# Outs of the first attention turned by transposes, and the last batch of the second attention in four score banks

## The diff under test

In the first attention the outs are turned by `transpose` instead of a matmul with a cut identity, so each half lands in 128 columns of ps_v, and the views for the reciprocal and the divide read them in that layout. The copy of the second half of outs stands ahead of the exponent of place 9 instead of behind it. In the second attention the last batch (the step in which no next batch is projected) computes the scores of all four groups first, groups 2 and 3 into the two projection banks, and its odd groups are mixed in ps_f instead of ps_mix. The buffer product is gone (curve is written in place), and the down weights of the shared experts are loaded during the middle block into a place of their own.

```diff
-                used = keep.identity[:, :].rearrange("p (q c) -> p q c", c=32)[:, :, 0:2 * BESIDE]
                 for half in range(2):
-                    column = (HEADS0 * half + HEADS0 // 2 * part) * BESIDE
-                    mm = pe.matmul(ps_v[:, column:column + HEADS0 // 2 * BESIDE].rearrange("p (q c) -> p q c", q=4),
-                                   outs[:, part, half * P:(half + 1) * P], used, start=True, stop=True)
+                    column = N0 * half + P * part
+                    mm = pe.transpose(ps_v[:, column:column + P], outs[:, part, half * P:(half + 1) * P], keep.identity[:, :])
                 mm.then_inc(outs_t, 1)
...
             def turned_outs():
-                return ps_v[:, 0:2 * HEADS0 * (HD0 + 1)].rearrange("p (m h c) -> p m h c", m=2, h=HEADS0)
+
+                return ps_v[:, :].rearrange("p (g c) -> p g c", c=32)[:, :, 0:2 * BESIDE].rearrange("p g (k c) -> p g k c", k=2)
+
+            def by_turned(tile):
+                return tile.rearrange("p m (g k) -> p (m g) k", k=2)
...
-                dve.reciprocal(sums_inv[:, :, :], turned_outs()[:, :, :, HD0]).then_inc(mixed_step, 1)
+                dve.reciprocal(by_turned(sums_inv[:, :, :]), turned_outs()[:, :, :, HD0]).then_inc(mixed_step, 1)
...
-                dve.tensor_tensor(mixed[:, :, :, :], turned_outs()[:, :, :, 0:HD0],
-                                  sums_inv[:, :, :].unsqueeze(3).broadcast_to([P, 2, HEADS0, HD0]),
+                dve.tensor_tensor(mixed[:, :, :, :].rearrange("p m (g k) d -> p (m g) k d", k=2), turned_outs()[:, :, :, 0:HD0],
+                                  by_turned(sums_inv[:, :, :]).unsqueeze(3).broadcast_to([P, HEADS0, 2, HD0]),
...
+                    if fourth is not None and v == 9:
+                        outs_out(fourth, 1)
                     b, u = unit_of(v, third, fourth)
                     if b is not None:
                         exponent(b, u)
                     if fourth is not None and v == 1:
                         outs_out(fourth, 0)
-                    if fourth is not None and v == 9:
-                        outs_out(fourth, 1)
...
+        def score_bank(b, g):
+            return ps_proj[g % 2] if b == NB - 1 and g >= 2 else ps_score[g % 2]
+
+        def mix_bank(b, g):
+            return ps_f if b == NB - 1 and g % 2 else ps_mix
...
+                    sp.dma_start(keep.shared_down[0:HEAD, 0, :], w.down_e[EXPERTS, 0:HEAD, :]).then_inc(shared_in, 16)
...
-                after(pe, probs_ready, GROUPS * b + g - 1)
+                if b == NB - 1 and g >= 2:
+                    pe.wait_ge(normed_ready, NP * NB)
+                else:
+                    after(pe, probs_ready, GROUPS * b + g - 1)
...
-                after(pe, out_read, n)
+                if b == NB - 1 and g:
+                    pe.wait_ge(out_read, n - 1)
+                    pe.wait_ge(f_done, NB)
+                else:
+                    after(pe, out_read, n)
...
                 if second is not None:
-                    score(second, 0)
+                    for g in range(GROUPS if first is None else 1):
+                        score(second, g)
...
-                    if second is not None and g + 1 < GROUPS:
+                    if second is not None and first is not None and g + 1 < GROUPS:
                         score(second, g + 1)
...
-                dve.scalar_tensor_tensor(product[:, k % 2, :], curve[:, k % 2, :], 1.0, ps_f[:, 0:PIECE],
+                dve.scalar_tensor_tensor(curve[:, k % 2, :], curve[:, k % 2, :], 1.0, ps_f[:, 0:PIECE],
...
-                after(act, hidden_ready, 2 * (PIECES * b + k) - 3)
+                after(act, hidden_ready, 2 * (PIECES * b + k) - 2)
```

More of the change, by code:

```diff
@@ L806, in middle_layers @@
         curve = sb("curve", [P, 2, PIECE])
-        product = sb("product", [P, 2, PIECE])
         hidden = sb("hidden", [P, F0])
@@ L907, in _ @@
                     sp.dma_start(keep.shared_gu[:, :, :, :], w.gu[EXPERTS:].rearrange("e (k p) n -> p e k n", p=P)).then_inc(shared_in, 16)
+                    sp.dma_start(keep.shared_down[0:HEAD, 0, :], w.down_e[EXPERTS, 0:HEAD, :]).then_inc(shared_in, 16)
+                    sp.dma_start(keep.shared_down[:, 1:3, :],
+                                 w.down_e[EXPERTS:].rearrange("e f n -> (e f) n")[HEAD:, :].rearrange("(k p) n -> p k n", p=P)).then_inc(shared_in, 16)
                 elif b >= 4 and b % 2 == 0 and b // 2 - 2 < EXPERTS // GROUP_E:
@@ L1003, in score @@
                     pe.wait_ge(turned_read, NP * (b + 1))
-                after(pe, probs_ready, GROUPS * b + g - 1)
+                if b == NB - 1 and g >= 2:
+                    pe.wait_ge(normed_ready, NP * NB)
+                else:
+                    after(pe, probs_ready, GROUPS * b + g - 1)
                 for h in range(SHARE):
-                    mm = pe.matmul(ps_score[g % 2][:, h * P:(h + 1) * P], q_t[:, b % 2, g, h * P:(h + 1) * P], k_t[:, b % 2, g, :],
+                    mm = pe.matmul(score_bank(b, g)[:, h * P:(h + 1) * P], q_t[:, b % 2, g, h * P:(h + 1) * P], k_t[:, b % 2, g, :],
                                    start=True, stop=True)
@@ L1012, in turn_weights @@
                 pe.wait_ge(weights_ready, n + 1)
-                after(pe, out_read, n)
+                if b == NB - 1 and g:
[3 more added lines that the diff above has]
+                    after(pe, out_read, n)
                 for h in range(SHARE):
-                    mm = pe.transpose(ps_mix[:, h * P:(h + 1) * P], probs[:, g % 2, h, :], keep.identity[:, :])
+                    mm = pe.transpose(mix_bank(b, g)[:, h * P:(h + 1) * P], probs[:, g % 2, h, :], keep.identity[:, :])
                 mm.then_inc(w_turned, 1)
@@ L1021, in mix @@
                 pe.wait_ge(w_t_ready, n + 1)
-                pe.matmul(ps_mix[:, :], values[:, b % 2, g * P:(g + 1) * P], weights_t[:, g % 2, :],
+                pe.matmul(mix_bank(b, g)[:, :], values[:, b % 2, g * P:(g + 1) * P], weights_t[:, g % 2, :],
                           start=True, stop=True).then_inc(out_ready, 1)
@@ L1120, in hide @@
                 dve.wait_ge(hidden_ready, 2 * (PIECES * b + k) + 1)
-                dve.scalar_tensor_tensor(hidden[:, k * PIECE:(k + 1) * PIECE], product[:, k % 2, :], gate_scale[:, b % 2, 0:1],
+                dve.scalar_tensor_tensor(hidden[:, k * PIECE:(k + 1) * PIECE], curve[:, k % 2, :], gate_scale[:, b % 2, 0:1],
                                          ps_f[:, PIECE:2 * PIECE], ALU.mult, ALU.mult).then_inc(hidden_ready, 1)
@@ L1174, in top @@
                 after(dve, probs_ready, n - 1)
-                dve.tensor_reduce(bias[:, g % 2, :], ps_score[g % 2][:, :].rearrange("p (h m) -> p h m", h=SHARE), AX, ALU.max,
+                dve.tensor_reduce(bias[:, g % 2, :], score_bank(b, g)[:, :].rearrange("p (h m) -> p h m", h=SHARE), AX, ALU.max,
                                   negate=True).then_inc(bias_ready, 1)
@@ L1193, in weights_out @@
                 after(dve, out_ready, n - 1)
-                dve.tensor_copy(weights_t[:, g % 2, :], ps_mix[:, :]).then_inc(w_t_ready, 1)
+                dve.tensor_copy(weights_t[:, g % 2, :], mix_bank(b, g)[:, :]).then_inc(w_t_ready, 1)
             def step(i):
@@ L1342, in exponents @@
                 for h in range(SHARE):
-                    op = act.activation(probs[:, g % 2, h, :], ps_score[g % 2][:, h * P:(h + 1) * P], ACT.Exp,
+                    op = act.activation(probs[:, g % 2, h, :], score_bank(b, g)[:, h * P:(h + 1) * P], ACT.Exp,
                                         bias=bias[:, g % 2, h:h + 1], accum_out=sums[:, g % 2, h:h + 1])
@@ L1379, in step @@
                         after(act, merged, n - 1)
-                        act.activation(out_t[:, g % 2], ps_mix[:, :].rearrange("p (h n) -> p h n", h=SHARE), ACT.Copy).then_inc(out_read, 1)
+                        act.activation(out_t[:, g % 2], mix_bank(second, g)[:, :].rearrange("p (h n) -> p h n", h=SHARE), ACT.Copy).then_inc(out_read, 1)
                     if third is not None and g == 0:
@@ L1552, in _ @@
         def _(sp):
-            sp.dma_start(keep.shared_down[0:HEAD, 0, :], w.down_e[EXPERTS, 0:HEAD, :]).then_inc(shared_in, 16)
-            sp.dma_start(keep.shared_down[:, 1:3, :],
-                         w.down_e[EXPERTS:].rearrange("e f n -> (e f) n")[HEAD:, :].rearrange("(k p) n -> p k n", p=P)).then_inc(shared_in, 16)
             for e in range(EXPERTS):
@@ L1586, in _ @@
         def _(pe):
-            pe.wait_ge(shared_in, 16)
+            pe.wait_ge(shared_in, 3 * 16)
             job_experts = {}
@@ L1658, in _ @@
                         after(pe, y_read, y - 1)
-                    if j == 0:
-                        pe.wait_ge(shared_in, 3 * 16)
                     parts = parts_of(j)
@@ L1921, in build @@
             keep.w_down = ctx.enter_context(nc.sbuf_tensor("w_down", [FH, EXPERTS, 2, D], F32, side="right"))
+            keep.shared_down = ctx.enter_context(nc.sbuf_tensor("shared_down", [P, 3, D], F32, side="right"))
```

(1 more changed line is left out.)

## The program it belongs to

```python
# first attention
scores = jnp.einsum('bdhn,bdhm->bhnm', q, k) / np.float32(np.sqrt(HD))
prob = jax.nn.softmax(scores, axis=-1)
x = jnp.einsum('bhnm,bdhm->bdhn', prob, v)
out = jnp.einsum('oi,bin->bon', Wm, x.reshape(b, d_model, n)) + bm[None, :, None]
...
# second attention
scores = jnp.einsum('bqhd,bkhd->bhqk', q, k) * scale
probs = jax.nn.softmax(scores, axis=-1)
out = jnp.einsum('bhqk,bkhd->bqhd', probs, v)
...
x = x + jnp.tanh(g_xattn[0]) * _L0_xattn_ref(_layernorm(x, axis=-1), ctx_2048, ctx_2048, ...)
x = x + jnp.tanh(g_ffn[0]) * _L0_ffn_ref(_layernorm(x, axis=-1), ...)
x = x + jnp.tanh(g_xattn[1]) * _L1_xattn_ref(_layernorm(x, axis=-1), ctx_2048, ...)
x = x + jnp.tanh(g_ffn[1]) * _L1_ffn_ref(_layernorm(x, axis=-1), ...)
```

## Baseline

| what | value |
|---|---|
| median of 3 runs | 1398.08 us (1395.77 to 1399.24) |
| profiled execution: its time / its span | 1399.35 us / 1397.5 us |
| mean granted TensorE clock | 0.971 |
| PE busy, share of the span | 1235.9 us, 88% |
| DVE busy | 827.4 us, 59% |
| ACT busy | 637.4 us, 46% |
| POOL busy | 625.2 us, 45% |
| PE busy from 156 to 327 us (first attention) | 154.08 of 171 us |
| DVE busy from 156 to 327 us | 127.52 of 171 us |
| PE busy from 940 to 985 us (end of the second attention) | 33.97 of 45 us |

### Its profile

How to read it: one execution, slowest core, us unless ns; L and a number is a source line. 1 busy time by engine, 2 the same in 40 slices (tenths; PEclk the granted TensorE clock), 3 DMA queues, 4 the chain that set the end, 5 groups by cost and what they waited for, 6 DMA issues and landing times. The chain is left out here.

```text
span 1397.5 us, 25202 instructions
## 1 busy us (share of the span) xinstructions
PE 1235.9 (88%) x7160; PEld 787.1 (56%) x7160; DVE 827.4 (59%) x2197; ACT 637.4 (46%) x1769; POOL 625.2 (45%) x717
## 2 busy tenths in 40 slices
PE   2699989984579999999999999997899999999998
PEld 1244444431256566666666566665677777777775
DVE  6788888862356666667666666664444343333345
ACT  2166666672255454555555555443333333333332
POOL 4334444421243345545544445443316566565651
PEclk9999999996599999999999999998999999999999
DMA  8335444413998011020200000001846666666667
GB/s 301 96 101 117 106 103 109 103 33 93 352 351 249 5 50 49 29 65 29 66 24 25 25 29 29 25 25 41 292 136 107 107 105 108 104 108 105 107 96 199
DMA packets 140842, 146.91 MB, mean 105 GB/s; under 512 B 13544, under 2 KB 132936, under 8 KB 140456
## 3 DMA queue, kind: packets, MB, share of 16 engines
q1 hardware_dynamic: 116648, 114.74, 29.0%
q0 software_dynamic: 24064, 30.57, 12.9%
HBM read 68.70 MB, written 76.16 MB: 104 GB/s over the span
## 5 line engine op out<-in xcount | busy, mean ns | idle before, releaser
L1845 POOL DMA_INDIRECT token_sums<-h_results,h_rows x128 | 197.4, 1542 | 158.8 <-DVE h_results L1824 80.0
L526 ACT ACTIVATE probs<-ps_prob 128x512 f32<-128x512 f32 x256 | 148.9, 597 | 87.4 <-PE ps_prob L294 85.4
L449 DVE TENSOR_REDUCE top<-ps_score 128x2 f32<-128x512 f32 x256 | 169.1, 684 | 16.8 <-PE ps_score L294 14.7
L1673 PE MATMUL h_ps_gu<-w_gu,h_x_t 128*128 x512 | 173.0, 460 | 0.1
L1686 ACT ACTIVATE h_act_gate<-h_ps_gu 128x176 f32<-128x176 f32 x160 | 50.8, 318 | 253.9 <-PE h_ps_gu L1673 253.9
L1807 DVE TENSOR_TENSOR h_h<-h_ps_gu,h_act_gate 128x176 f32<-128x176 f32 x160 | 54.6, 341 | 151.7 <-ACT h_act_gate L1686 145.4
L1663 PE MATMUL h_ps_y<-w_down,h_h_t 88*128 x512 | 134.5, 385 | 0.0
L977 PE MATMUL g_ps_proj<-w_q,g_x_t 128*128 128x512 f32 x256 | 122.3, 600 | 9.6 <-ACT g_values L1360 9.6
L1032 PE MATMUL g_ps_x<-w_o,g_out_t 128*128 128x256 f32 x512 | 122.4, 382 | 0.7 <-ACT g_out_t L1380 0.7
L1343 ACT ACTIVATE g_probs<-g_ps_score,g_bias 128x128 f32<-128x128 f32 x256 | 90.8, 376 | 62.9 <-DVE g_bias L1175 62.9
L769 POOL DMA_INDIRECT expert_rows<-r_xn,r_send_row x96 | 99.5, 1036 | 39.1 <-issue 23.6
(11 more groups left out here) (221 smaller groups left out, 2496.6 us busy)
## 6 DMA issues: line engine op xcount, KB each, us to landing
expert_rows<-empty SPq DMA_DIRECT2D x3, 6800.0 KB, 44.8
h_rows<-expert_rows SPq DMA_DIRECT2D x128, 136.0 KB, 2.5
stack_scratch<-parts SPq DMA_DIRECT2D x192, 64.0 KB, 2.0
w_gu<-in_d_gu SPq DMA_DIRECT2D x32, 352.0 KB
q_stack<-stack_scratch SPq DMA_DIRECT2D x32, 192.0 KB, 3.3
k_stack<-stack_scratch SPq DMA_DIRECT2D x32, 192.0 KB, 4.4
expert_rows<-empty SPq DMA_DIRECT2D x1, 5848.0 KB, 24.7
w_down<-in_d_down SPq DMA_DIRECT2D x8, 704.0 KB
```

Source lines behind the costliest of these rows:

```text
L449: dve.tensor_reduce(top[:, b % 2, half, j, 2 * couple:2 * couple + 2], ps_score[j][:, :].rearrange("p (k n) -> p k n", k=2), AX, ALU.max). ...
L526: act.activation(probs[:, couple % 2, half, j], ps_prob[j][:, :].rearrange("p (k n) -> p k n", k=2), ACT.Exp, scale=float(HD0) ** -0.5).th ...
L1673: mm = pe.matmul(ps_gu[s % 2][:, 0:2 * FE].unsqueeze(1), x_t[:, (turns(s) - 1) % 2, k, :], up_weights(s, k), start=(k == 0), stop=(k == KE ...
L1845: pool.indirect_dma_start(keep.sums[n % 2][:, :], bass.IndirectOffsetOnAxis(ap=rows[:, n % ROWS_AHEAD, :].bitcast(U32)[:, ROW_TOKEN:ROW_TO ...
```

## Forecast, written ahead of the run

The prediction took TensorE and VectorE, both nearly full and waiting for each other in turn, to bound the first attention. It summed 1398 - 8 - 6 = 1384 us, 1375 to 1393 in 8 of 10 cases.

## On the chip

Change in run time: -1.2%.

The kernel after took 1382.7 us (median of 4 runs, 1380.67 to 1386.16), the kernel before 1397.26 us in the runs beside it: a ratio of 0.9879, with a 95% interval of 0.985 to 0.9908, so about 17 us less by the ratio and 14.6 us less by the two medians. The profiled execution took 1381.25 us, its span was 1379.4 us, and its mean granted TensorE clock 0.975 (0.971 before).

The account below looks back on a forecast made before the run.

Parts of the forecast that it names:

- 8 us from the first attention: First attention: 0.5 to 0.6 us gained in each step, over 14 or so steps, 8 us.
- 6 from the end of the second: Last batch of the second attention: all scores ahead and two banks for the mix give 5 to 6 us.
- a wait of 0.64 us: First attention step: TensorE stands 0.64 us before the second turn of outs, whose copy stands behind an exponent on ScalarE.
- half of it to come home: First attention: of about 1.1 us offered per step, 0.5 to 0.6 us gained, as VectorE has little idle there.
- twice 0.23 us of work: First attention step: two turns of outs, each 0.44 us as a transpose instead of 0.67 us, offer TensorE twice 0.23 us.
- The way to no gain that was named: First attention: exponent delayed 0.38 us loses some 4 us, the tail gives back 6, time stays 1396 us; same time 0.11.
- two waits for scores and one for a bank: Second attention's last batch: transposes follow mixes directly, about 3 us, 2 us and up to 0.8 us for the bank.
- the first wait: Second attention's last batch: transposes at 964.67 us come after a later group's scores (961.16 us); about 3 us to gain.
- the second wait: Second attention's last batch: transposes at 972.74 us come after a later group's scores (969.76 us); 2 us to gain.

## Afterwards

### Why the prediction was right, and where its parts were not

The forecast was 1384 us, 8 us from the first attention and 6 from the end of the second; measured were 1382.7 us, 14.6 us less than before by the medians and 17 us by the ratio. The main cause of the gain is the copy of the outs ahead of the exponent: with that alone the kernel took 1387.89 us against 1400.47 (ratio 0.9915, 0.9885 to 0.9946), 12 us: TensorE had stood 8.5 us for that copy in 14 steps, and then no longer did. The rest is the last batch of the second attention: with that alone 1394.5 us (ratio 0.9964), 5 us. Together 17 us, about what the whole change gave (ratio 0.9879). The steps carry most of the copy's part: some 13 of them, 0.7 us shorter each, are 9 us, inside the interval of 8 to 16 us that the ratio gives, and 9 us is also what parts runs of equal granted clock (1386.9 against 1396.1 us at 0.973 or 0.974). The other 3 us go with a higher clock in the runs with the copy; why it was higher is open.

The first attention was said to be bounded by TensorE and VectorE in turn, with about 1.1 us per step on offer (a wait of 0.64 us and twice 0.23 us of turning) and half of it to come home, 0.5 to 0.6 us. What came home was the whole wait and little of the work. An undisturbed step went from 16.0 to 15.3 us with the copy alone and to 15.1 us with both. That the forecast of 8 us lies close to the copy's 9 us is in part luck, as it was reached by halving a sum of both. The step that failed is "twice 0.23 us of work": it was counted as part of what can come home. TensorE's busy time per step did fall from 14.9 to 14.4 us, but the transposes alone left the kernel where it was (ratio 1.0, 0.9973 to 1.0027), and taking them out of the finished kernel made it no slower (1380.2 against 1385.91 us, overlapping intervals). In the finished kernel what was saved turned into waiting: TensorE's weight loads stood longer for VectorE's maxima (46.3 us with the transposes, 32.9 us without, between 80 and 300 us). VectorE is busy for 13.6 of the 15.1 us of a step, so there is little left for TensorE to gain. Without the early copy the work did come home in the undisturbed step (16.0 to 15.5 us), but these runs had a lower clock (0.967 in the mean against 0.970), which took it back: at equal clock (0.969 or 0.970) they were almost 4 us faster than before. Whether the transposes cause the lower clock is not shown.

The way to no gain that was named, a later exponent that holds up the next probabilities, did not come: in the whole first attention TensorE's weight loads for the probabilities waited 4.3 us for ScalarE after the change and 4.6 us before.

The last batch was forecast to give 5 to 6 us by order, from two waits for scores and one for a bank. The stretch from the turn of its last normalised tokens to the experts shrank by 7.2 us in the traces (63.7 to 56.5 us), and the experts' start by 1.6 us more. About 5.3 us of these 8.8 also came when TensorE only computed the same scores once more without anybody reading them, because the clock then stayed full in the last batch (1.00, where before it was 0.60 for 10 us). So the forecast put to order what was in part the clock: the durations that it read at the first wait (1.91 us for scores, 1.11 us for transposes) were those of the lower clock; at the second wait the same work took 1.14 and 0.66 us. Over many runs both gains are smaller, as the time that the clock stays low differs between executions (in another trace with the old last batch it was 0.83 over the same 10 us): the last batch alone gave 5 us, and the unread scores a ratio of 0.9987 (0.9964 to 1.001), not told apart from none. At equal clock (0.973 or 0.974) the runs with the last batch's change were 2.6 us faster than before, so by this estimate about half of the 5 us is order and half goes with the clock. The forecast of 6 us met the measured 5 in part by a cause that it had not named.

Nothing was expected of the earlier load of the shared weights and of curve written in place, and no effect shows: the two stretches around the experts' start took 56.5 and 45.7 us in the whole change, 56.5 and 45.6 us without these two edits. They were not tried by themselves.

### What to carry to other kernels

Where two engines are nearly full, taking away a wait of one of them can be worth more than taking away work: moving one copy of 0.38 us per step on a third engine removed 0.6 us of wait in each step and gave 12 us, while 0.5 us less work per step on TensorE gave nothing that could be measured in the whole time. Before counting saved work, look which engine or transfer the next instruction waits for, and check whether the durations in the rows were taken at full clock. Where the clock differs between executions of one kernel, compare runs of equal mean clock as well as medians.

### What the runs showed of the hardware

A transpose of 128x128 f32 took 272 to 273 ns and one record on TensorE. A f32 matmul took two records: 274 ns each with the cut identity (72 columns), 275 ns each in the 128x128 scores. Two turns together took 0.44 us as transposes and 0.67 us as matmuls. The Trainium skill ("TensorE: Matmul & The Clock Gate", Part 4: PE-mode transpose) gives about 275 ns for a transpose in one kernel's context, beside a figure for bf16; the f32 transposes of these traces lie close to it.

The granted clock was at one of two levels: 1.00 (2.4 GHz) or 0.50 (1.2 GHz). It fell in the last batch of before, where TensorE had waited 2.44 us and then 0.78 us, and inside the first attention after waits of 1.4 to 2.5 us for the rows of maxima; yet the kernel with the copy alone went through such a wait of 1.91 us at full clock, and the kernel before through one of 1.63 us. A step in which it fell took 17 to 19 us instead of 14 to 16. The time of a run goes with it: the kernel before took 1396.72 us at a mean clock of 0.974 and 1409.88 at 0.963, and the finished kernels with and without the transposes took the same time at the same clock (1383.26 and 1383.61 us at 0.975). Runs with the transposes had lower clocks more often (0.969 to 0.977, against 0.974 to 0.977 without them, six runs each of the finished kernel); whether the transposes cause that was not tried.
